# A graph layer's third propagation pass with twelve gathered windows, pieces placed by a plan, and k, v stored from SyncE's queue

**Trace summary.** How to read it: one execution, slowest core, us unless ns; L and a number is a source line. 1 busy time by engine, 2 the same in 40 slices (tenths; PEclk the granted TensorE clock), 3 DMA queues, 4 the chain that set the end, 5 groups by cost and what they waited for, 6 DMA issues and landing times.

```text
span 2924.0 us, 51935 instructions
## 1 busy us (share of the span) xinstructions
PE 2405.2 (82%) x18584; PEld 1913.3 (65%) x18584; DVE 1973.8 (68%) x3870; ACT 1021.2 (35%) x1659; POOL 1318.1 (45%) x1379
## 2 busy tenths in 40 slices
PE   7786777777779999999999955778777877778787
PEld 6675666666668888888777745555555555555554
DVE  8897999999983433343444446677777777777775
ACT  0004666666660000000111124444544445444444
POOL 1382000000006774771000037777777777777750
PEclk9999999999999999999999977899999999999999
DMA  3016555655559998997666634666666666666654
GB/s 84 8 23 156 224 218 222 233 220 218 226 207 348 343 340 291 330 325 277 238 238 238 239 124 133 184 203 199 201 199 208 203 200 200 198 206 202 203 178 124
DMA packets 231496, 614.98 MB, mean 210 GB/s; under 512 B 62908, under 2 KB 160022, under 8 KB 202304
## 3 DMA queue, kind: packets, MB, share of 16 engines
q1 hardware_dynamic: 158832, 403.92, 40.3%
q0 software_dynamic: 58416, 148.17, 16.7%
q10 hardware_dynamic: 14112, 61.02, 5.9%
HBM read 518.02 MB, written 95.80 MB: 210 GB/s over the span
## 4 chain that ended last, share of the span: by engine, by line
PE 48%; ACT 20%; DVE 13%; issue 8%; DMA 3%; POOL 3%; ACTq 3%; DVEq 1%; POOLq 0%; SPq 0%
PE acc L1715 12%; PE pair L1762 7%; ACT r_l L838 6%; PE acc L1728 5%; DVE sc L1271 4%; PE acc L1661 4%; ACT r_zq L782 4%; PE pair L1779 4%; ACT r_l L840 3%; PE psA L1599 3%; POOL r_rows L706 2%; DVE r_rows L1269 2%; ACTq L765 2%; PE pair L1681 1%; PE pair L1798 1%
## 5 line engine op out<-in xcount | busy, mean ns | idle before, releaser
L706 POOL DMA_INDIRECT r_rows<-kv_tab,idx_cur x882 | 835.1, 947 | 274.0 <-issue 272.5
L1715 PE MATMUL acc<-r_zq,r_rows 128*128 128x256 f16 x3920 | 433.3, 273 | 6.3 <-DMA r_rows<-adj 4.4
L1715 PEld LDWEIGHTS acc<-r_zq,r_rows 128*128 128x128 bf16 x3920 | 384.5, 98 | 52.2 <-issue 4.6
L696 POOL DMA_INDIRECT r_oh<-z_tab,src_all x324 | 316.1, 975 | 135.0 <-issue 101.6
L1762 PE MATMUL pair<-r_zq,r_l 128*128 128x128 f32 x1764 | 239.5, 291 | 157.1 <-DVE r_rows L1269 88.2
L1779 PE MATMUL pair<-r_oh,r_w 128*128 128x512 bf16 (+1 forms) x1716 | 363.6, 367 | 0.0
L782 ACT CAST r_zq<-pair 128x784 bf16<-128x784 f32 x392 | 305.6, 836 | 163.9 <-PE pair L1681 163.4
L1762 PEld LDWEIGHTS pair<-r_zq,r_l 128*128 128x128 f32 x1764 | 216.9, 198 | 190.3 <-DVE r_rows L1269 108.0
L688 POOL DMA_DIRECT2D z_tab<-r_zq x49 | 26.4, 539 | 614.6 <-DVE r_zq L1079 614.6
L1836 PE MATMUL acc<-r_rows,r_oh 128*128 128x136 f32 x1764 | 228.7, 291 | 87.1 <-DVE r_rows L1283 87.1
L1728 PE MATMUL acc<-r_zq,r_rows 128*128 128x256 f16 x2401 | 293.6, 273 | 1.9 <-DVE r_zq L1079 1.9
(11 more groups left out here) (229 smaller groups left out, 3628.7 us busy)
## 6 DMA issues: line engine op xcount, KB each, us to landing
r_rows<-adj SPq DMA_DIRECT2D x129, 1568.0 KB
adj<-r_zq SPq DMA_DIRECT2D x49, 1568.0 KB, 5.4
r_oh<-adj SPq DMA_DIRECT2D x132, 512.0 KB, 4.3
r_rows<-in_edge_attr ACTq DMA_DIRECT2D x49, 1152.0 KB, 5.7
r_tab<-drow_tab SPq DMA_DIRECT2D x49, 576.0 KB, 4.4
r_rows<-kv_tab,idx_cur POOLq DMA_INDIRECT x882, 3.2
r_rows<-adj SPq DMA_DIRECT2D x12, 640.0 KB, 4.4
kv_tab<-store POOLq DMA_DIRECT2D x49, 128.0 KB, 6.1
```

The source lines that it names most:

```text
L696: pool.indirect_dma_start(zrows[:, n % 2, k, :], None, z_tab[t], bass.IndirectOffsetOnAxis(ap=src_all[:, w, k:k + 1], axis=0)).then_inc(s_ ...
L706: pool.indirect_dma_start(rows[:, w.mod(2), k * D2:(k + 1) * D2], None, kv_tab, bass.IndirectOffsetOnAxis(ap=idx_cur[:, w.mod(2), k:k + 1] ...
L1715: m = mm(acc[:, G % 2, 0:D2], aslot[:, d % 3, s, :], z[:, s, :], start=(s == 0), stop=(s == NW - 1))
```

**Starting point.**

| what | value |
| --- | --- |
| time, median of 3 runs | 2927.53 us (2925.74 to 2928.43) |
| the profiled execution | 2925.7 us, span 2924.0 us |
| TensorE matmul, busy | 2405.2 us (82%) |
| VectorE, busy | 1973.8 us (68%) |
| GpSimd, busy | 1318.1 us (45%) |
| DMA, mean over the span | 210 GB/s |
| matmuls of the third pass (line 1728) | 2401, from 1355.8 to 1708.3 us |

**Task.**

```python
x = _layernorm(x + _L0_gnn_ref(...))
# L1
h0 = h
x = h
for _ in range(3):
    msg = (x * norm_out[:, None])[src]
    agg = jax.ops.segment_sum(msg, dst, num_segments=N)
    x = 0.5 * (agg * norm_in[:, None]) + 0.5 * h0
return x @ W.T
# after L1
x = _layernorm(x + _L1_gnn_ref(...))
# L2
Q = x @ Wq.T + bq; K = x @ Wk.T + bk; V = x @ Wv.T + bv
score = exp(clip(sum(K[src] * Q[dst]) / 4, -5, 5))
...
```

**Patch.** The third pass takes 12 of its 49 windows from gathered rows, 5, 9, 13, 16 and so on. For this its z is stored to HBM as well, by ScalarE's queue during the second pass. The pieces on TensorE are no longer tied to a place in the next window: a plan counts matmuls from the end of each window's sum, and puts the four pieces 0, 5, 25 and 30 matmuls behind a start that is at least 12 matmuls after the end and 2 after the last piece of the window before. VectorE joins the next window's sum ahead of adding the biases of q, k and v, and the normed rows have a buffer of their own (`yc`). The k, v rows are stored by SyncE's queue, between its loads of the adjacency: after the sum of dense window w, the rows up to w - 2. The buffer of rows v is written once rows v - 2 have landed. The pass is unrolled in place of a loop of six windows.

```diff
 SPARSE = tuple(range(6, NW, 5))
-SPARSE_STEPS = 2
-GATHERED = [(t, w) for t in range(SPARSE_STEPS) for w in SPARSE]
-DENSE = [(t, w) for t in range(SPARSE_STEPS) for w in range(NW) if w not in SPARSE]
+SPARSE_LAST = (5, 9, 13, 16, 20, 24, 28, 31, 35, 39, 43, 47)
+SPARSE_OF = (SPARSE, SPARSE, SPARSE_LAST)
+GATHERED = [(t, w) for t in range(L1_STEPS) for w in SPARSE_OF[t]]
+DENSE = [(t, w) for t in range(L1_STEPS) for w in range(NW) if w not in SPARSE_OF[t]]
...
-        s_zst = [sem(f"z_rows_stored{t}") for t in range(SPARSE_STEPS)]; s_zg = [sem(f"z_rows_gathered{i}") for i in range(2)]
+        s_zst = [sem(f"z_rows_stored{t}") for t in range(L1_STEPS)]; s_zg = [sem(f"z_rows_gathered{i}") for i in range(2)]
+        s_kvst = [sem(f"kv_rows_stored{i}") for i in range(2)]
...
-                def load_adjacency(w, G):
-                    slot = w.plus(len(DENSE)).mod(3)
-                    sp.wait_ge(s_fagg, G.v + 1)
-                    sp.dma_start(aslot[:, slot, :, :].rearrange("p w n -> p (w n)"),
-                                 adj[bass.ds(w.v, 1), :, :, :].rearrange("a p w n -> p (a w n)")).then_inc(s_a[slot], 16)
+                def store_kv(e):
+                    sp.wait_ge(s_store, e + 1)
+                    sp.dma_start(kv_tab[e * P:(e + 1) * P, :], store[:, e % 2, :]).then_inc(s_kvst[e % 2], 16)
+                stored = 0
                 sp.wait_ge(s_edge, NW + CREDIT)
                 for d, (t, w) in enumerate(DENSE):
                     if d >= 3:
                         sp.wait_ge(s_fagg, summed(*DENSE[d - 3]))
+                        if DENSE[d - 3][0] == L1_STEPS - 1:
+                            while stored <= DENSE[d - 3][1] - 2:
+                                store_kv(stored)
+                                stored += 1
                     sp.dma_start(aslot[:, d % 3, :, :].rearrange("p w n -> p (w n)"),
                                  adj[w, :, :, :].rearrange("p w n -> p (w n)")).then_inc(s_a[d % 3], 16)
-                windows(sp, SPARSE_STEPS, load_adjacency, 6)
...
                 load_dst_row(W(0, 1, 0))
+                for e in range(stored, NW):
+                    store_kv(e)
...
                 for n, (t, w) in enumerate(GATHERED):
-                    if w == SPARSE[0]:
+                    if w == SPARSE_OF[t][0]:
                         pool.wait_ge(s_zst[t], 16 * NW)
                     if n >= 2:
                         pool.wait_ge(s_fagg, summed(*GATHERED[n - 2]))
                     for k in range(K):
                         pool.indirect_dma_start(zrows[:, n % 2, k, :], None, z_tab[t],
                                                 bass.IndirectOffsetOnAxis(ap=src_all[:, w, k:k + 1], axis=0)).then_inc(s_zg[n % 2], 16)
-                store_rows(0, kv_tab)
+                for i in range(2):
+                    pool.wait_ge(s_kvst[i], 16 * ((NW + 1 - i) // 2))
...
                 skewed_twice(act, l0, lambda: copy_tables(1))
-                for w in range(NW):
-                    act.wait_ge(s_z, NW + w + 1)
-                    act.dma_start(z_tab[1][w * P:(w + 1) * P, :], zp[1][:, w, :]).then_inc(s_zst[1], 16)
+                for t in range(1, L1_STEPS):
+                    for w in range(NW):
+                        act.wait_ge(s_z, t * NW + w + 1)
+                        act.dma_start(z_tab[t][w * P:(w + 1) * P, :], zp[t % 2][:, w, :]).then_inc(s_zst[t], 16)
                 windows(act, 0, l1_last)
...
+            def next_onehot(step, v):
+                if v in SPARSE_OF[step]:
+                    n = GATHERED.index((step, v)) + 2
+                    if n < len(GATHERED):
+                        sparse_onehot(n)
+
...
-                    else:
-                        windows(dve, step, l1, 6)
-                    s0 += n1 * NW
-                return s0
+                        next_onehot(step, v)
+                    s0 += 3 * NW
+                link = Chain(dve, s_dve, 6 * NW, s_spare, s0)
+
+                def joined(v):
+                    w = W(0, v, 0)
+                    G = (L1_STEPS - 1) * NW + v
+                    dve.wait_ge(s_fagg, G + 1 + 3)
+                    p = acc[:, G % 2, :]
+                    link(V.tensor_scalar(yb[:, :], p[:, 0:D], column(nin, w), None, ALU.mult))
+                    V.scalar_tensor_tensor(yb[:, :], p[:, D:D2], column(nin, w), yb[:, :], ALU.mult, ALU.add).then_inc(s_facc, 1)
+                    dve.wait_ge(s_facc, G + 1 + CREDIT)
+                    V.scalar_tensor_tensor(xs[:, :], at_window(X, w), 0.5, yb[:, :], ALU.mult, ALU.add).then_inc(s_h, 1)
+                    next_onehot(L1_STEPS - 1, v)
+
+                def layer_normed(v):
+                    w = W(0, v, 0)
+                    dve.wait_ge(s_mm, MM1 + v * 2 + 1)
+                    link(V.tensor_tensor(yb[:, :], psA[:, 0:D], at_window(X, w), ALU.add))
+                    moments(link, yb[:, :])
+                    dve.wait_ge(s_std, VAR1 + v + 1)
+                    link(V.reciprocal(rstd[:, :], std[:, :]))
+                    normalised(link, yc[:, :], yb[:, :]).then_inc(s_h, 1)
+                    link(normalised(link, at_window(X, w), yb[:, :]))
+
+                def qkv_added(v):
+                    dve.wait_ge(s_mm, MM1 + v * 2 + 2)
+                    link(V.tensor_tensor(Q[:, v, :], psA[:, 0:D], bqkv[:, 0:D], ALU.add))
+                    if v >= 2:
+                        dve.wait_ge(s_kvst[v % 2], 16 * (v // 2))
+                    V.tensor_tensor(store[:, v % 2, :], psA[:, D:3 * D], bqkv[:, D:3 * D], ALU.add).then_inc(s_store, 1)
+                joined(0)
+                for v in range(NW):
+                    layer_normed(v)
+                    if v + 1 < NW:
+                        joined(v + 1)
+                    qkv_added(v)
+                link.end()
+                return s0 + 6 * NW
...
-            def propagate_mixed(phase, z):
+            def propagate(phase, z, pieces=()):
                 pe.wait_ge(s_z, (phase + 1) * NW)
+                pieces = list(pieces)
+                step = 0
                 for w in range(NW):
                     G = phase * NW + w
                     pe.wait_ge(s_facc, G + 1)
-                    if w in SPARSE:
+                    sparse = w in SPARSE_OF[phase]
+                    if sparse:
                         n = GATHERED.index((phase, w))
                         pe.wait_ge(s_oh16, n + 1)
                         pe.wait_ge(s_zg[n % 2], (n // 2 + 1) * 16 * K)
-                        for k in range(K):
-                            m = mm(acc[:, G % 2, 0:D2], oh16[:, n % 2, k // 2, :, k % 2], zrows[:, n % 2, k, :], start=(k == 0), stop=(k == K - 1))
...
+                    steps = K if sparse else NW
+                    for s in range(steps):
+                        if sparse:
+                            lhs, rhs = oh16[:, n % 2, s // 2, :, s % 2], zrows[:, n % 2, s, :]
+                        else:
+                            lhs, rhs = aslot[:, d % 3, s, :], z[:, s, :]
+                        m = mm(acc[:, G % 2, 0:D2], lhs, rhs, start=(s == 0), stop=(s == steps - 1))
+                        if s == steps - 1:
+                            m.then_inc(s_fagg, 1)
+                        step += 1
+                        while pieces and pieces[0][0] <= step:
+                            _, piece, e = pieces.pop(0)
+                            piece(e)
+                for _, piece, e in pieces:
+                    piece(e)
+
+            def turn_normed(e):
+                pe.wait_ge(s_h, H1 + e.v * 2 + 2)
+                turn(psB[:, 0:P], yc[:, :], ident[:, :]).then_inc(s_tp, 1)
+
+            def out_joined(e):
+                if e.v >= 1:
+                    pe.wait_ge(s_store, e.v)
+                l1_out(e)
+
+            def last_pieces():
+                plan, end, free = [], 0, 0
+                for v in range(NW):
+                    end += K if v in SPARSE_LAST else NW
+                    at = max(end + 12, free + 2)
+                    for later, piece in ((0, l1_turn), (5, out_joined), (25, turn_normed), (30, l1_qkv)):
+                        plan.append((at + later, piece, W(0, v, 0)))
+                    free = at + 30
+                return plan
...
-                propagate_mixed(0, zp[0])
-                propagate_mixed(1, zp[1])
-                propagate(2, zp[0], D2, {14: l1_turn, 18: l1_out, 37: l1_turn_x, 41: l1_qkv})
+                propagate(0, zp[0])
+                propagate(1, zp[1])
+                propagate(2, zp[0], last_pieces())
```

More of the change, by code:

```diff
@@ L222, in build @@
         adj = dram("adj", (NW, P, NW, P), BF16)
-        z_tab = [dram(f"z_tab{t}", (NPAD, D2), F16) for t in range(SPARSE_STEPS)]
+        z_tab = [dram(f"z_tab{t}", (NPAD, D2), F16) for t in range(L1_STEPS)]
         drow_tab = dram("drow_tab", (NW, CHUNK), F16)
@@ L1214, in l1_steps @@
                 sparse_onehot(1)
[L1215 to L1223, removed]
+                for step in range(L1_STEPS - 1):
```

(21 more changed lines are left out.)

**Estimate beforehand.** The prediction took TensorE to set the pace of the third pass, busy 334.22 of 340 us. Its sum was 2927.5 - 40 - 5 + 18 = 2900 us, between 2882 and 2918, with faster at 0.88.

**Outcome.** New time over old: 0.9824, so faster.

The changed kernel takes 2876.61 us (median, 2874.24 to 2878.66), the kernel before took 2927.98 us beside it: a ratio of 0.9824, 95% interval 0.9807 to 0.9841, 51.4 us less. The profiled execution took 2874.24 us, its span is 2872.5 us.

A forecast was written before the change was run, and what follows sets the result against it.

The forecast's parts named there:

- The matmuls taken away: Third pass, TensorE: a gathered window has 18 matmuls instead of 49, so 12 x 31 x 0.109 = 40 us less.
- The places of the pieces: Third pass, TensorE: placing turn and output earlier or later saves perhaps 0.1 us a window, 5 us.
- The stalls at gathered windows: Third pass, TensorE: new stalls around each gathered window, together 2.3 x 12, less where there is slack: 18 us added.
- The first was the output product: Gathered windows: the next output matmul waits for the q, k, v bank, read late behind a 1.35 us one-hot: 1.3 us.
- the k, v buffer: Gathered windows: the copy into it waits for a store's landing, 3 to 4 us after issue: about 1 us of stall.
- The forecast's way to a slower kernel: Stores landing in 6.1 us stall each gathered window about 5 us, 60 in all against 45: 2942 us; slower 0.05.
- off the path: GpSimd, third pass: 18 gathers take at most 25 us, while four windows, one gathered, last about 26 us.

**Why the prediction's direction was right and its size half of the measured.**

The forecast was 2900 us, 27.5 less; the kernel took 2876.6, 51.4 less. It was a sum of three terms. 40 us were matmuls taken away, since twelve windows are summed with 18 matmuls on gathered rows in place of 49. 5 us came from where the pieces stand: these are a finished window's four fp32 products on TensorE (the turn, which transposes the joined sum, the output product, the second turn, and the product for q, k and v), which interrupt the next window's sum. 18 us were new stalls at the gathered windows. The second term failed, the third was too large. Both misses go the same way and make up most of the 24 us between forecast and result: the part outside the gathered windows gained 21 us and not 5, and 11 us came back as waits and not 18.

**The main cause.** TensorE paced the third pass before and after (busy 334.22 of 340 and 268.47 of 280 us), and the pass, from its first sum matmul to its last q, k, v product, went from 358.1 to 308.3 us, 49.8 of the 51.4. Taken apart by runs that hold part of the change, the lengths of the pass make a chain:

| what the run has | pass, us | step, us |
| --- | --- | --- |
| the kernel before | 358.1 | |
| the same without VectorE's wait for its own write of the k, v rows | 343.7 | -14.4 |
| that wait gone, pass unrolled, k, v stored by SyncE's queue, normed rows in their own buffer | 345.1 | +1.3 |
| and the new places of the pieces | 333.4 | -11.7 |
| and VectorE joining the next window's sum ahead of the q, k, v add | 336.8 | +3.4 |
| and twelve gathered windows: the whole change | 308.3 | -28.4 |

So 28 us came from the gathered windows and 21 from edits that changed nothing in what is computed for a dense window. The main cause of the 21, and of the gain that the forecast lacked, is the wait that is gone: 14.4 us of the pass. The +1.3 is no difference: the run times overlap, 2912.3 to 2914.1 and 2913.2 to 2917.8 us. The +3.4 is one: 2901.8 to 2905.3 and 2907.2 to 2909.8.

**The matmuls taken away: right.** 12 windows with 31 matmuls less, at the 0.107 us that one takes in the timeline, are 40 us. With all windows dense the pass is 28.4 us longer than in the change, so about 11 us of the 40 were given back.

**The places of the pieces, 5 us forecast: this step failed.** The prediction put the placing of the turn and the output product at perhaps 0.1 us a window, and let nothing else change outside the gathered windows. With everything of the change except the gathered windows the kernel took 2907.9 us against 2931.4 beside it, 23.5 us less. Two things were missed. First, the new code leaves out a wait that the old one ended each window with: VectorE waited until its own write of the k, v rows to their buffer was done, although nothing on VectorE reads them. In the trace before, the join of the next window (VectorE's scaling of its finished sum, which the turn transposes) started 0.23 us after that write had ended, and TensorE's weight load for the turn waited for the join, 19.0 us in 47 windows; without the wait it was 2.3 us in 8. The prediction did not see that a line was gone. The old kernel with only this line taken out ran in 2913.3 us against 2928.6, 15.3 us less. The Trainium skill, in "VectorE: DVE Perf Modes", section "The DRAIN you can't avoid", reports that eight chained copies take as long with a semaphore after each as with one after the last. Here the trace differs: with the wait the join began 0.23 us after the write's end, without it 0.08 us before the end, and the measurement decides. The same section says that a next operation that isn't held starts earlier; the trace agrees, with that 0.08 us.

Second, the places themselves, put at 0.1 us a window, are worth 11.7/49 = 0.24 with VectorE's old order and 8.3/49 = 0.17 with the new one. The new plan gives the output product, the second turn and the q, k, v product one matmul more behind the piece ahead of each, and the turn stands three matmuls earlier. With the old places and the old order TensorE's weight loads waited 0.26 us for the output, 0.20 for the q, k, v product and 0.16 for the second turn in the mean, in most windows. Only the places as a whole were moved, not one piece at a time.

**VectorE's new order, the join ahead of the q, k, v add: no gain.** The prediction named it only as the cause of a stall at the gathered windows. It also does nothing for the dense ones: with the old places of the pieces the pass was 345.1 us in either order, with the new ones 3.4 us shorter in the old order. What costs the 3.4 us is the turn, which the plan puts three matmuls earlier: its weight load waited 10.9 us in 48 windows with the join ahead of the add and 1.7 us in 2 with the old order, while the output product's weight load waited as long in both (7.6 and 7.8 us). Why the join is later when VectorE stands ready for it (0.29 us after the sum's end, against 0.21) no run shows.

**The stalls at gathered windows, 18 us forecast: both mechanisms were there, with 9.2 us.** The first was the output product, which waits until VectorE has added the biases of q, k and v, an add that stands behind a one-hot of 1.35 us (the matrix for a later gathered window). It waited at ten windows and not twelve, since the last two gathered windows have no later one to prepare: 0.62 to 0.84 us each where 1.3 was forecast, 7.2 us in all. The second was the k, v buffer, which is written again only once its last rows have landed. It made VectorE wait ten times, 4.9 us in all, but only two of these waits reached TensorE, with 1.8 and 0.2 us, where about 1 us was forecast for each gathered window. The rows landed 2.1 us after their issue in the median and not 3 to 4; where TensorE lost the 1.8 us, the add came 4.1 us after the stores' issue. The forecast's way to a slower kernel, 2942 us, took the 6.1 us of the stores on GpSimd's queue and 5 us of stall at each gathered window; neither came. The Trainium skill, in "DMA: Bandwidth & Descriptors", section "Issuing engine by pattern", calls SyncE's and ScalarE's path generally the faster one. The trace agrees: 2.1 against 6.1 us, though the two were also issued at other moments.

**The stalls are not a price that could be saved alone.** With the one-hot moved behind the add the 9.2 us went, and the kernel took 2878.0 us, a ratio of 0.9819 to the kernel before, against 0.9824 with the change as it is. The waits turned into the second turn's (3.6 us, at ten gathered windows) and into waits for gathered rows, from 1.3 to 5.0 us. GpSimd, called off the path in the prediction, gathered 23 us for each of twelve windows without a break from 1359.1 to 1634.0 us: it just kept up, as the 25 against 26 us of the forecast said, and is the next limit of this pass.

What stays open: how the 11 us that came back divide exactly. TensorE's waits in the trace are 9.2 us of the output product, 1.3 for gathered rows and 0.9 for a sum's buffer; but the waits of the turn's weight load also fell, from 10.9 us with all windows dense to 4.5, and matmul records are missing from the traces.

**What to carry to other kernels.**

When a loop is rewritten, list the waits of the old body that the new one no longer has, not only the order of its work: a single wait of VectorE for its own write, on the way to the busiest engine's next input, was worth 15 us in 49 windows. Where a piece that interrupts a dense stream of matmuls waits a little in every window, try it one matmul later: here three weight loads that waited 0.16 to 0.26 us each were worth 0.24 us a window, and a turn put three matmuls earlier gave 0.07 of it back when its input came late. And before a stall is tuned away, look whether another engine already runs without a break beside it.

**What the runs showed of the hardware that was not expected.**

A VectorE instruction without a wait started 0.08 us before the one ahead of it had ended; with a wait for that one's semaphore it started 0.23 us after the end, 0.3 us a time. A 128 KB store landed 2.1 us after its issue on SyncE's queue (median; 1.7 to 11.2) while adjacency loads and gathers held the DMA engines at a share of 0.77, where stores on GpSimd's queue had taken 6.1 us at a share of 0.67.
